# Local attention on eight cores: values projected per tile of 128 tokens and re-cut through DRAM

### Which function is being tuned?

```python
def local_attention(q, k, v):
    bq, bk, bv = (t.reshape(b, h, nw, w, d) for t in (q, k, v))      # w = 32
    bk2, bv2 = (look(bk), look(bv))          # each window with the one before it
    ...
    sim = jnp.where(mask, -jnp.finfo(sim.dtype).max, einsum('bhwie,bhwje->bhwij', bq, bk2) * QK_SCALE)
    attn = jax.nn.softmax(sim, -1)
    out = jnp.einsum('bhwij,bhwje->bhwie', attn, bv2)

for i in range(DEPTH):                       # DEPTH = 6
    x = attn_layer(shift_tokens(x), Wqkv[i], q_scale[i], k_scale[i], Wo[i]) + x
    x = ffn_layer(shift_tokens(x), ln_g[i], ln_b[i], W1[i], b1[i], W2[i], b2[i]) + x
```

### What was edited?

The values of a layer are projected in tiles of 128 tokens (4 tiles in layers 0 to 2, 3 in layers 3 to 5), for each half of the columns: 42 projections over the six layers where there were 80. They are copied to a token-ordered tile `v_tok`, stored to a DRAM buffer half by half (behind the swaps of units 1 and 4), and read back from there into `v_win`, chunk by chunk (behind the swaps of units 2 and 5). The first attention product of each half waits for its read-back. The projections are done in steps -4, -3 (first half) and -1, 0 (second half), and the next layer's weights are asked for behind the swaps of units 2 to 7, where it was 0 to 5.

```diff
+    VT = -(-nk // P)
+    VALUES_IN = {-4: range(0, 2), -3: range(2, VT), -1: range(VT, VT + 2), 0: range(VT + 2, 2 * VT)}
...
+            def store_values(half):
+                for e in range(2):
+                    sp.wait_ge(sem.v_copied[e], copies_by((half + 1) * VT, e))
+                full = nk // P
+                sp.dma_start(r.v_rows[half, 0:full * P, :].rearrange("(i p) d -> p i d", p=P), r.v_tok[:, half, 0:full, :]).then_inc(sem.v_stored, 16)
+                if nk > full * P:
+                    sp.dma_start(r.v_rows[half, full * P:nk, :], r.v_tok[0:nk - full * P, half, full, :]).then_inc(sem.v_stored, 16)
+
+            def place_windows(half):
+                stores = sum(2 * (-(-LAYERS[i].keys // P) - LAYERS[i].keys // P + 1) for i in range(l))
+                sp.wait_ge(sem.v_stored, 16 * (stores + (half + 1) * (VT - nk // P + 1)))
+                for odd in range(2):
+                    windows = r.v_rows[half, odd * qc:odd * qc + lay.chunks * qc, :].rearrange("(j r) d -> r j d", r=2 * qc)
+                    sp.dma_start(r.v_win[0:kc, odd:lay.chunks:2, half * BT:(half + 1) * BT], windows[0:kc, :, :]).then_inc(sem.v_placed[half], 16)
...
             for u in range(UNITS):
                 swap_halves(u)
-                if l + 1 < DEPTH and u < W_DMAS:
-                    load_weights(sp, r, sem, l + 1, u)
+                if u in (1, 4):
+                    store_values(u // 4)
+                if u in (2, 5):
+                    place_windows(u // 5)
+                if l + 1 < DEPTH and u >= UNITS - W_DMAS:
+                    load_weights(sp, r, sem, l + 1, u - (UNITS - W_DMAS))
...
             def project_values(j):
-                half, c = j // lay.chunks, j % lay.chunks
+                half, i = j // VT, j % VT
                 if j >= 2:
-                    pe.wait_ge(sem.v_copied[j % 2], (v_done + j) // 2)
-                u = j // 2 - 4
-                if u > 0:
-                    pe.wait_ge(*((sem.turned_copied, 2 * unit(u)), (sem.out_copied, slot(u)))[j % 2])
-                first = k0 + c * qc
-                pe.matmul(v_bank(j)[0:kc, :], r.ys[:, first:first + kc], r.w_v[s][:, half * BT:(half + 1) * BT], start=True, stop=True
+                    pe.wait_ge(sem.v_copied[j % 2], copies_by(j, j % 2))
+                first, size = k0 + i * P, tile_tokens(i)
+                pe.matmul(v_bank(j)[0:size, :], r.ys[:, first:first + size], r.w_v[s][:, half * BT:(half + 1) * BT], start=True, stop=True
                           ).then_inc(sem.v_made, 1)
...
                 wait(pe, sem.out_copied, slot(t))
                 if there(t):
-                    pe.wait_ge(sem.v_copied[1], values_by(t))
+                    pe.wait_ge(sem.v_copied[1], copies_by(values_by(t), 1))
+                    pe.wait_ge(sem.v_placed[t // 4], 32 * (l + 1))
...
-                        act.copy(r.v_win[0:kc, c, half * BT:(half + 1) * BT], v_bank(j)[0:kc, :]).then_inc(sem.v_copied[0], 1)
+                        act.copy(r.v_tok[rows, j // VT, j % VT, :], v_bank(j)[rows, :]).then_inc(sem.v_copied[0], 1)
```

More of the change, by code:

```diff
@@ L1060, in windowed_attention @@
     s_ps, t_ps, o_ps = r.banks[4:6], r.banks[6], r.banks[7]
-    VS = 2 * lay.chunks
-    v_done = sum(2 * LAYERS[i].chunks for i in range(l))
+    VT = -(-nk // P)
+    VALUES_IN = {-4: range(0, 2), -3: range(2, VT), -1: range(VT, VT + 2), 0: range(VT + 2, 2 * VT)}
+    v_done = sum(2 * -(-LAYERS[i].keys // P) for i in range(l))
     mask = slice(sum(LAYERS[i].cols for i in range(l)), sum(LAYERS[i].cols for i in range(l + 1)))
@@ L1066, in values_in, with copies_by @@
     def values_in(t):
-        return range(min(VS, 2 * (t + 4)), min(VS, 2 * (t + 4) + 2))
+        return VALUES_IN.get(t, ())
+    def copies_by(upto, e):
+        assert v_done % 2 == 0
+        return v_done // 2 + (upto + 1 - e) // 2
     def values_by(t):
-        return (v_done + min(VS, 2 * (t + 5))) // 2
+        return sum(len(values_in(i)) for i in range(-4, t + 1))
     def there(u):
@@ L1091, in v_bank, with tile_tokens @@
         return (t_ps, o_ps)[j % 2]
+    def tile_tokens(i):
+        return min(P, nk - i * P)
     with nc.Block() as block:
@@ L1181, in turn @@
                 wait(pe, sem.turned_copied, 2 * n + part)
-                pe.wait_ge(sem.v_copied[0], values_by(u))
+                pe.wait_ge(sem.v_copied[0], copies_by(values_by(u), 0))
                 for g in range(lay.pairs):
@@ L1239, in copy_values @@
                     if j % 2 == 0:
-                        half, c = j // lay.chunks, j % lay.chunks
+                        rows = slice(0, tile_tokens(j % VT))
                         act.wait_ge(sem.v_made, v_done + j + 1)
-                        act.copy(r.v_win[0:kc, c, half * BT:(half + 1) * BT], v_bank(j)[0:kc, :]).then_inc(sem.v_copied[0], 1)
+                        act.copy(r.v_tok[rows, j // VT, j % VT, :], v_bank(j)[rows, :]).then_inc(sem.v_copied[0], 1)
             def square(u):
@@ L1316, in copy_values @@
                     if j % 2 == 1:
-                        half, c = j // lay.chunks, j % lay.chunks
+                        rows = slice(0, tile_tokens(j % VT))
                         dve.wait_ge(sem.v_made, v_done + j + 1)
-                        dve.tensor_copy(r.v_win[0:kc, c, half * BT:(half + 1) * BT], v_bank(j)[0:kc, :]).then_inc(sem.v_copied[1], 1)
+                        dve.tensor_copy(r.v_tok[rows, j // VT, j % VT, :], v_bank(j)[rows, :]).then_inc(sem.v_copied[1], 1)
             def multiply(u, i):
@@ L1702, in semaphores @@
     sem.v_copied = [ctx.enter_context(nc.semaphore(f"v_copied{e}")) for e in ("_act", "_dve")]
+    sem.v_stored = ctx.enter_context(nc.semaphore("v_stored"))
+    sem.v_placed = [ctx.enter_context(nc.semaphore(f"v_placed{half}")) for half in range(2)]
     return sem
@@ L1924, in _ @@
                     shift_tokens(dve, r, sem, slice(0, WIN))
+            r.v_rows = nc.dram_tensor("value_rows", (2, 5 * P, BT), fp32, kind="Internal").ap()
             for l in range(DEPTH):
                 with ExitStack() as a:
-                    r.v_win = sb(f"v_win{l}", [KC_MAX, 8, INNER], within=a)
+                    r.v_tok = sb(f"v_tok{l}", [P, 2, -(-LAYERS[l].keys // P), BT], within=a)
+                    r.v_win = sb(f"v_win{l}", [KC_MAX, LAYERS[l].chunks, INNER], within=a)
                     r.products = sb(f"products{l}", [P, 2, 4, WIN], within=a)
```

### Where does the old version spend its time?

How to read it: one execution, slowest core, us unless ns; L and a number is a source line. 1 busy time by engine, 2 the same in 40 slices (tenths; PEclk the granted TensorE clock), 3 DMA queues, 4 the chain that set the end, 5 groups by cost and what they waited for, 6 DMA issues and landing times. The chain is left out here.

```text
span 975.7 us, 18329 instructions; the slowest of 8 cores (962.3 to 975.7 us)
## 1 busy us (share of the span) xinstructions
PE 793.1 (81%) x6391; PEld 433.6 (44%) x6391; DVE 632.3 (65%) x1630; ACT 533.6 (55%) x1514; POOL 212.6 (22%) x263
## 2 busy tenths in 40 slices
PE   2667788635799999997989798888889889878987
PEld 1357322311133332333446545564565555556566
DVE  4997799709577777741577477547747655664763
ACT  2311566410355555565588468647846756674772
POOL 0100100011100000000265036404612531550440
PEclk9778898655599999998899999999999899799986
DMA  4100050055000000000531053006205303310210
GB/s 116 35 1 1 10 154 0 13 81 62 8 1 2 1 1 1 1 2 1 145 82 41 2 161 77 20 4 178 62 2 144 73 17 104 88 31 13 61 28 6
DMA packets 31255, 44.63 MB, mean 46 GB/s; under 512 B 7215, under 2 KB 26808, under 8 KB 30264
## 3 DMA queue, kind: packets, MB, share of 16 engines
q1 hardware_dynamic: 28428, 42.13, 17.8%
q0 software_dynamic: 1152, 0.68, 0.4%
q10 hardware_dynamic: 1584, 0.66, 0.4%
HBM read 20.48 MB, written 0.13 MB: 21 GB/s over the span
## 5 line engine op out<-in xcount | busy, mean ns | idle before, releaser
L911 DVE TENSOR_REDUCE part_max<-psum 128x1 f32<-128x512 f32 (+3 forms) x256 | 148.7, 635 | 54.3 <-PE psum L787 51.5
L899 ACT ACTIVATE weights<-psum 128x936 f32<-128x936 f32 (+3 forms) x128 | 109.6, 884 | 124.5 <-PE psum L816 101.0
L1281 ACT ACTIVATE probs<-psum,neg_max,q_scale 128x86 f32<-128x86 f32 (+5 forms) x320 | 130.0, 424 | 47.1 <-DVE neg_max L1363 47.1
L1334 DVE TENSOR_TENSOR products<-psum,tabs 128x464 f32<-128x464 f32 (+5 forms) x192 | 89.4, 526 | 44.4 <-ACT sq_k L1251 28.8
L787 PE MATMUL psum<-k_all,q_all 49*128 49x512 bf16 (+3 forms) x256 | 63.1, 411 | 36.5 <-DVE part_max L911 20.0
L1419 POOL TENSOR_TENSOR probs<-probs,inv_sums 128x344 f32<-128x344 f32 (+5 forms) x96 | 64.2, 670 | 101.1 <-DVE inv_sums L1372 63.5
L1122 PE MATMUL psum<-ys,w_qk 128*128 128x464 f32 (+5 forms) x192 | 75.0, 515 | 8.8 <-PEq L1450 6.5
L1199 PE MATMUL psum<-turned_sb,v_win 86*64 86x54 f32 (+5 forms) x1280 | 56.6, 233 | 30.8 <-DVE turned_sb L1380 30.3
L1134 PE MATMUL psum<-w_v,ys 128*86 128x512 f32 (+5 forms) x160 | 78.9, 617 | 0.0
L1380 DVE COPY turned_sb<-psum 86x512 f32<-86x512 f32 (+5 forms) x96 | 56.9, 592 | 31.6 <-PE psum L1184 31.4
L1199 PEld LDWEIGHTS psum<-turned_sb,v_win 86*64 86x64 f32 (+5 forms) x1280 | 50.4, 145 | 42.6 <-DVE turned_sb L1380 41.1
(11 more groups left out here) (240 smaller groups left out, 1508.8 us busy)
## 6 DMA issues: line engine op xcount, KB each, us to landing
w_qk<-in_w_qk SPq DMA_DIRECT2D x6, 1024.0 KB
swapped<-products SPq DMA_DIRECT2D x32, 116.0 KB, 2.3
swapped<-products SPq DMA_DIRECT2D x32, 108.0 KB, 2.3
swapped<-products SPq DMA_DIRECT2D x32, 98.0 KB, 2.2
w_v<-in_w_v SPq DMA_DIRECT2D x6, 512.0 KB
wo<-in_w_out SPq DMA_DIRECT2D x6, 512.0 KB
swapped<-products SPq DMA_DIRECT2D x32, 90.5 KB, 2.2
swapped<-products SPq DMA_DIRECT2D x32, 81.5 KB, 2.2
```

The costliest lines, as they stand in the source:

```text
L899: act.activation(r.weights[:, g % 4, :, q0:BT], r.pairs[g % 2][:, :, q0:BT], ACT.Exp).then_inc(sem.exp_done, 1)
L911: dve.tensor_reduce(r.part_max[:, half, qt, kb:kb + 1], slot_bank(slot)[:, 0:max_keys(qt, kb)], AX.X, ALU.max).then_inc(sem.slot_taken, 1)
L1281: e = act.activation(r.probs[:, n % 3, part, g * kc:(g + 1) * kc], s_ps[part][:, g * kc:(g + 1) * kc], ACT.Exp, bias=r.neg_max[:, n % 2, i ...
L1334: dve.tensor_tensor(r.products[:, n % 2, j, x0:WIN], bank[:, 0:WIN - x0], r.tabs[:, s, j, x0:WIN], ALU.mult).then_inc(sem.multiplied, 1)
```

### How fast was the old version?

| | us |
|---|---|
| median of 3 runs | 984.46 (983.44 to 1009.05) |
| the profiled execution | 977.64 |
| its span on the slowest core | 975.7 (cores: 962.3 to 975.7) |
| TensorE matmul busy | 793.1 (81%) |
| VectorE busy | 632.3 (65%) |
| ScalarE busy | 533.6 (55%) |
| GpSimd busy | 212.6 (22%) |

### What did the forecast say?

TensorE was taken to set the pace while a layer's eight units project. From 984 us, 24 us came off for removed projections and 15 us were added for delayed swaps: 975 us, range 957 to 994.

### What happened to the run time?

The kernel now needs 15.2% more time.

The kernel takes 1133.36 us (median of 4 runs, 1128.79 to 1137.69) against 988.8 us for the kernel before, timed beside it: 1.152 times as long, with an interval of 1.143 to 1.161. This ratio, like the ratios and mean clocks further down, takes in only runs in the chip's faster state (without those in which cores ran longer at a lower clock), so it differs a little from the quotient of the medians. The span of the slowest core grew from 975.7 to 1127.0 us. The forecast was 975 us.

The account below looks back on a forecast made before the run.

Parts of the forecast that it names:

- the duration of the read-back: Each half of a wide layer reads 1.3 MB back at an estimated 243 GB/s, about 5.5 us.
- The wait of the first attention product is short or absent: Local-attention layers: the first attention product waits little or not at all for the read-back, landing and issue near 14 us.
- The 17 us counted as room for it: Time from the end of the second unit's swaps (572.2) to the first attention product (589.74).
- The swap of halves pays instead: Swaps share the queue with values and weights; their delay costs some 2.5 us a layer, 15 us in all.
- the 8 us that were foreseen: The fourth unit's swap, behind 1.3 MB of values and 1 MB of weights, lands about 8 us later.
- The removed projections give 24 us: Six local-attention layers: 80 value projections become 42, 36 us less of TensorE, shortening the layers by about 24 us.
- a whole 1.5 us for each emptied step: Gain per emptied fill step after a layer's first, which was counted at about 1 us.
- The next layer's weights asked for two units later: Moving the weights back from the second unit's swap returns under 1 us.
- The strongest way to the other side: Store and read-back take twice the estimate, attention product waits 5 to 7 us per layer: near 1006 us; slower by over 2%: 0.11.

### Why was the prediction wrong?

**The main cause.** The kernel became 15% slower because the read-back of the values addresses 86, 82, 92 and 87 partitions in the first four layers, and then runs on only 2, 2, 4 and 3 of the 16 DMA engines (DMA shares of 0.14, 0.13, 0.25 and 0.21). At 49 GB/s in layer 1 it clogs the one queue that also carries the swaps of the rotary halves. Rounding the partition count up to 96 (80 in the last layer), at more bytes, brought the kernel from 1133 to 999 us, from 1.152 to 1.017 times the kernel before.

**The step that failed: the duration of the read-back.** The prediction took 243 GB/s, what the queue had moved in the kernel before per busy share of all 16 engines, and so 5.5 us for each half of a wide layer. That rate is one of all engines. The measured 49 GB/s make it an estimated 27 us for the 1.34 MB of layer 1; the attention product behind it came free 35 us after its issue (628.80 to 664.15). Four fifths of the bytes that the rate came from were swaps of 32 partitions and weights, nearly all on 128; as the partition counts of large transfers, 86, 82, 92 and 87 were new, and the diff's read-back names them (`v_win[0:kc, ...]`, with kc the keys of a chunk, 82 in layer 1). The Trainium skill, DMA: Bandwidth & Descriptors, in its section on why a DMA increments its semaphore by 16, gives the number of engines as the largest count up to 16 that divides the outer dimension of both sides. By that rule the 2 of 16 engines for 82 partitions could be read off beforehand, and the trace agrees with it (DMA share 0.13, close to 2/16, there, and 0.25 for 92). The rate fell by a factor of 5 and not of 8, as each of the two engines moved some 25 GB/s, and each of sixteen some 14 (225/16).

**"The wait of the first attention product is short or absent": wrong for this kernel, but taking it away gains nothing.** It waited 79 us in sum, five times. With that wait taken out and the slow transfers kept, the kernel still took 1129 us, since the late swaps alone stop TensorE as long. The 17 us counted as room for it were also too many: the read-back stands behind the third unit's swaps, not the second's, and these were issued until 576.4 us in the kernel before, 13 us ahead of the product. On 16 engines that was room enough, with 3.0 us of waiting in all.

**"The swap of halves pays instead": right as a mechanism, far too small as a term.** It was put at 2.5 us a layer, 15 us in all. On few engines the queue does not merely delay what lies in it: SyncE itself is held, 7.1 us at the read-back and 12.9 us at the next weight load, which had taken 0.60 us, so the fourth unit's swap is not even issued. Its sum comes some 30 us late, and the engines behind it stop: two projections of TensorE that lay 10.8 us apart now lie 35 us apart. With 16 engines the same swap is summed 6.6 us later after its issue than before, near the 8 us that were foreseen, but the trip then costs some 26 us in all (ratio 1.0172 with it, 0.9911 without), not 15. The prediction took slack for most of the delay; in layer 1 VectorE waited 2.55 us for the summed keys. A part that the prediction did not have is the clock: with the trip on 16 engines TensorE was busy 377.4 us in the six layers, without the trip 363.6 us for as many products of the same shapes, at a lower mean granted clock (0.875 against 0.895 over the runs). What lowered it was not tried.

**"The removed projections give 24 us": too large.** The busy time of the value projections fell as counted, 78.9 to 41.5 us. With neither store nor read-back the kernel gains 0.9% (interval 0.5 to 1.3%), about 9 us. The term was a whole 1.5 us for each emptied step, but a steady step of layer 1 went only from 8.17 to 7.54 us: with TensorE's work gone, it stands 1.5 us (0.35 us before) for VectorE's copy of the turned weights. In that run's trace the granted TensorE clock was also lower in four of the six layers (0.88 against 0.95 in layer 3, which took 70.7 us against 68.1 us although it had less to do), and TensorE's busy time in the six layers fell by 21.5 us only. How the shortfall divides between the two was not tried.

**The next layer's weights asked for two units later: as foreseen, small.** Put back early, with the read-back on 16 engines, the ratio was 1.0159 against 1.0172, within the intervals. With the read-back on few engines, where the first weights held SyncE for 12.9 us ahead of the fourth swap, it was not tried.

**The strongest way to the other side**, store and read-back at twice the estimated time, with the attention product and the swaps waiting and 1006 us in the end, named the right place and the wrong cause and size: it had eight cores crowd the memory, where the cause was the partition count (with 96 partitions the queue kept 225 GB/s, all eight cores at work). The read-back was five times slower in the widest layers, and those two layers became 49 and 47 us longer. Even on 16 engines, the change as a whole loses 1.7%: about 9 us gained against 26 us lost.

### What carries over to other kernels?

Before a new transfer is priced, look at the partition count on both its sides: the queue's average rate came from transfers on many engines, and did not hold for one on two. If the count is not a multiple of 16, try to round it up and let the extra rows go unused. And where latency-critical small transfers share a queue with bulk ones, price the delay of the small ones, in issue as well as in flight, before the wait for the bulk itself.

### What did the runs show of the hardware?

- A read-back of 82 partitions kept the DMA engines 13% busy at 49 GB/s, one of 96 kept them 94% busy at 225 GB/s. By estimate from these, that is near 25 GB/s for each of two engines and 14 GB/s for each of sixteen.
- An issue on SyncE can block for long: a 1 MB load took 12.90 us to issue behind a read-back of 82 partitions, on two engines, and 0.48 us behind the same values read back as 96 partitions. The Trainium skill, Perfetto Trace Analysis, section on the HWDGE DMA instruction, says that the profiled interval of such an instruction covers the generation of its descriptors and not the movement of its data. The trace agrees: the read-back's issues ended at 635.91 us, and the queue went on at 49 GB/s until 648 us at least.
- TensorE did nothing from 641.2 to 664.15 us in layer 1, and its granted clock fell: 1.00 from 636 to 642 us, 0.58 on average from 642 to 649, 0.50 (1.2 of 2.4 GHz) from 649 to 668 us. The key projection after the stall took 3.14 us where it takes 1.66 us at the full clock.
